# Conditioned FFN on one core: merged matrices of batches 5 and 7 built on ScalarE and VectorE, with a new call order

### Which function is being tuned?

```python
def cond(hidden_states, W, b, coeff, mask):          # 8 batches of 128 x 512, W 512 x 512
    output = jnp.einsum('bsi,oi->bso', hidden_states, W) + b
    sign = (2 * mask - 1).astype(hidden_states.dtype)    # mask 8 x 512 x 512, int32
    diff = jnp.einsum('bsi,bio->bso', hidden_states, sign)
    return output + diff * coeff[:, None, None]

def ffn(x, W_gate, W_up, W_down):                    # D = 512, F = 1376
    return (silu(x @ W_gate.T) * (x @ W_up.T)) @ W_down.T

x + ffn(cond(x, W, b, coeff, mask), W_gate, W_up, W_down)
```

### What does the change do?

In batches 5 and 7 the merged matrix is formed as (W - c) + 2c*mask. ScalarE writes W - c into the tile that later holds M's high part, and VectorE multiplies the integer mask by 2c and adds it; GpSimd's four sign passes of these batches are gone. Two tiny VectorE operations prepare -c and 2c. The call lists of all five engines are ordered anew; the cut below shows the parts of the order at the start, around transpose 5 and at the start of the down projection. GpSimd's gate_lo(1) stays, now after gate_lo(0).

```diff
--- before.py
+++ after.py
+LESS_C = (5, 7)
...
+        neg_c = at("neg_c", [P, B], o_small + 544)
+        two_c = at("two_c", [P, B], o_small + 576)
...
+        w_less = [at(f"w_less{s}", [P, KT, D], o_raw + 16384 * s) for s in range(2)]
...
         @block.sync
             load_x(0)
+            load_x(1)
             load_w(2)
             load_w(3)
-            load_x(1)
+            load_x(3)
+            load_mask(0)
+            load_coeff()
+            load_bias()
             load_x(2)
-            load_gate(0)
-            load_mask(0)
-            load_bias()
-            load_coeff()
+            load_mask(2)
             load_mask(1)
             load_x(4)
...
         @block.gpsimd
             make_sign(4, 1)
-            sign_in_place(5, 0)
-            sign_in_place(5, 1)
-            gate_lo(1)
-            sign_in_place(7, 0)
-            sign_in_place(7, 1)
             make_sign(6, 1)
...
         @block.scalar
+            def less_c(b, i):
+                a.wait_ge(s_coeff, 2)
+                for k in (2 * i, 2 * i + 1):
+                    a.wait_ge(s_w_in[k], 16)
+                if b - 2 in M_TYPE or b - 2 >= BH:
+                    a.wait_ge(s_h, b - 1)
+                nc.scalar.activation(w_less[b % 2][:, 2 * i:2 * i + 2, :], w[:, 2 * i:2 * i + 2, :], ACT.Identity,
+                                     bias=neg_c[:, b:b + 1]).then_inc(s_sg[b % 2][i], 1)
...
+            split_w(0)
             split_x(0)
-            split_w(0)
+            split_x(1)
             split_w(1)
             split_w(2)
             split_w(3)
-            split_x(1)
...
         @block.vector
+            def scale_coeff():
+                v.wait_ge(s_coeff_in, 16)
+                nc.vector.tensor_scalar(neg_c[:, :], coeff[:, :], -1.0, None, ALU.mult).then_inc(s_coeff, 1)
+                nc.vector.tensor_scalar(two_c[:, :], coeff[:, :], 2.0, None, ALU.mult).then_inc(s_coeff, 1)
...
             def make_m(b, i):
                 v.wait_ge(s_sg[b % 2][i], nth(b))
+                if b in LESS_C:
+                    v.wait_ge(s_mask_in[MASK_SLOT[b]][i], 16 * turn(b))
+                    tiles = mask_of(b)[:, 2 * i:2 * i + 2, :]
+                    nc.vector.scalar_tensor_tensor(
+                        out=tiles.bitcast(f32), in0=tiles, scalar=two_c[:, b:b + 1],
+                        in1=w_less[b % 2][:, 2 * i:2 * i + 2, :], op0=ALU.mult,
+                        op1=ALU.add).then_inc(s_m[b % 2][i], 1)
+                    return
...
             def t1(n):
                 v.wait_ge(s_af0lo, n + 1)
+                v.wait_ge(s_act_b, 2 * n + 1)
...
             t_sums(4)
-            make_sign(6, 0)
             gate_lo(3)
+            make_m(7, 0)
+            t_low(4)
+            make_m(7, 1)
             evacuate_h(5)
+            split_x(7)
             gate_lo(4)
-            t_low(4)
...
+            act_b(10)
             t1(4)
+            form_lo(1)
             down_t2()
-            form_lo(1)
...
         @block.tensor
             project_w(0)
             project_w(1)
+            project_sign(0)
             project_w(2)
-            project_sign(0)
+            project_w(3)
             project_sign(1)
             transpose_h(0)
-            project_w(3)
...
+            p2(2)
             project_w(6)
-            p2(2)
+            transpose_h(5)
             p1(4)
-            transpose_h(5)
+            p2(3)
             project_sign(6)
...
             p3(10)
+            down_first(0, 1)
+            down_first(0, 2)
+            down_first(1, 2)
+            down_first(1, 3)
             down_first(0, 3)
-            down_first(1, 1)
-            down_first(1, 2)
             down_first(0, 4)
-            down_first(1, 3)
             down_first(1, 4)
             down(1, 0)
```

More of the change, by code:

```diff
@@ L168, in build @@
         s_xhi, s_xlo = sem("s_xhi"), sem("s_xlo")
+        s_coeff = sem("s_coeff")
         s_sg, s_m, s_mhi = ([[sem(f"{n}{r}_{i}") for i in range(2)] for r in range(2)] for n in ("s_sg", "s_m", "s_mhi"))
@@ L240, in _ @@
             load_x(0)
+            load_x(1)
             load_w(2)
             load_w(3)
-            load_x(1)
+            load_x(3)
+            load_mask(0)
+            load_coeff()
+            load_bias()
             load_x(2)
-            load_gate(0)
-            load_mask(0)
-            load_bias()
-            load_coeff()
+            load_mask(2)
             load_mask(1)
             load_x(4)
-            load_x(3)
-            load_mask(2)
             load_mask(3)
+            load_gate(0)
+            load_gate(1)
+            load_x(5)
             load_mask(4)
             load_mask(5)
-            load_gate(1)
+            load_gate(2)
+            load_mask(6)
             load_x(6)
-            load_gate(2)
-            load_x(5)
-            load_mask(6)
             load_gate(3)
             load_gate(4)
+            load_x(7)
             load_mask(7)
-            load_x(7)
             load_gate(5)
+            load_gate(7)
             load_gate(6)
+            load_gate(8)
+            load_raw(0)
             load_raw(1)
-            load_gate(7)
-            load_raw(0)
-            load_gate(8)
+            load_gate(10)
             load_gate(9)
-            load_gate(10)
             load_raw(2)
@@ L372, in _ @@
             make_sign(1, 1)
-            gate_lo(0)
             make_sign(2, 1)
             make_sign(3, 1)
+            gate_lo(0)
+            gate_lo(1)
             make_sign(4, 1)
-            sign_in_place(5, 0)
-            sign_in_place(5, 1)
-            gate_lo(1)
-            sign_in_place(7, 0)
-            sign_in_place(7, 1)
             make_sign(6, 1)
             s1(0)
+            s3(0)
             s2(0)
-            s3(0)
+            s4(0)
+            s3(1)
             s1(1)
             s2(1)
-            s4(0)
             s4(1)
-            s3(1)
             s1(2)
+            s2(2)
+            s4(2)
             s3(2)
@@ L394, in _ @@
             s3(3)
-            s2(2)
-            s4(2)
             s2(3)
@@ L400, in _ @@
             s2(4)
+            s3(4)
             s4(4)
-            s3(4)
-            ds(0)
-            s3(5)
             s1(5)
@@ L407, in _ @@
             s4(5)
+            s3(5)
             s1(6)
+            s3(6)
             s2(6)
-            s3(6)
             s4(6)
+            s1(7)
             s3(7)
-            s1(7)
+            ds(0)
             s2(7)
@@ L416, in _ @@
             s4(7)
+            s3(8)
             s2(8)
-            ds(1)
-            s3(8)
             s4(8)
@@ L422, in _ @@
             s1(9)
+            ds(1)
             s2(9)
             s4(9)
+            ds(2)
             s3(10)
@@ L427, in _ @@
             s2(10)
-            ds(2)
             s4(10)
@@ L601, in _ @@
             split_x(4)
+            less_c(5, 0)
+            split_hT(0)
             gate_hi(0)
-            split_hT(0)
             split_hT(1)
+            gate_hi(1)
+            split_x(5)
             split_hT(2)
             split_hT(3)
-            gate_hi(1)
+            gate_hi(2)
             m_high(5, 0)
             keep_p1(0)
-            split_x(5)
-            gate_hi(2)
+            less_c(5, 1)
+            keep_p1(1)
+            split_x(6)
+            m_high(5, 1)
             take_hT(4)
-            m_high(5, 1)
+            keep_p1(2)
             gate_hi(3)
-            split_x(6)
-            keep_p1(1)
+            silu_a(0)
+            less_c(7, 0)
+            t_high(4)
+            less_c(7, 1)
+            split_x(7)
             gate_hi(4)
-            t_high(4)
-            silu_a(0)
-            keep_p1(2)
+            silu_a(1)
+            m_high(7, 0)
             keep_p1(3)
-            silu_a(1)
             gate_hi(5)
-            m_high(7, 0)
             take_hT(5)
-            split_x(7)
             m_high(7, 1)
             keep_p1(4)
+            t_high(5)
             silu_a(2)
             gate_hi(6)
-            t_high(5)
+            gate_hi(7)
             keep_p1(5)
             silu_a(3)
-            gate_hi(7)
             take_hT(6)
+            gate_hi(8)
+            t_high(6)
+            keep_p1(6)
+            keep_p1(7)
             silu_a(4)
[L637 to L641, removed]
             weights_hi(0)
             gate_hi(9)
+            silu_a(5)
             silu_a(6)
+            keep_p1(8)
             take_hT(7)
@@ L647, in _ @@
             silu_a(7)
-            keep_p1(8)
+            seed(0)
             keep_p1(9)
+            t_high(7)
             keep_p1(10)
-            t_high(7)
+            weights_hi(1)
             silu_a(8)
-            seed(0)
-            weights_hi(1)
             silu_a(9)
+            take_u2(0)
             silu_a(10)
-            take_u2(0)
             seed(1)
             take_u4(0)
+            gate_b(0)
+            seed(2)
             take_u2(1)
             weights_hi(2)
+            af0_hi(0)
             take_u4(1)
```

(227 more changed lines are left out.)

### What does the profiler show before the change?

How to read it: one execution, slowest core, us unless ns; L and a number is a source line. 1 busy time by engine, 2 the same in 40 slices (tenths; PEclk the granted TensorE clock), 3 DMA queues, 4 the chain that set the end, 5 groups by cost and what they waited for, 6 DMA issues and landing times.

```text
span 206.7 us, 2517 instructions
## 1 busy us (share of the span) xinstructions
PE 200.9 (97%) x896; PEld 164.6 (80%) x896; DVE 154.0 (75%) x172; ACT 107.0 (52%) x146; POOL 72.3 (35%) x69
## 2 busy tenths in 40 slices
PE   7899999999999999999999999999999999999994
PEld 5478889888888888888888888887886888888882
DVE  0656598989998764565939399489999994879931
ACT  3603238566867782565475445358358656346000
POOL 2223554053076025249961997590600000000000
PEclk9999999999999999999999999999999999999999
DMA  5999998470731039441203112100000000000252
GB/s 146 390 355 413 361 281 285 119 263 34 231 125 51 0 113 442 209 128 76 89 16 128 75 57 75 74 0 2 2 0 3 0 0 0 0 3 0 101 224 80
DMA packets 8940, 25.59 MB, mean 124 GB/s; under 512 B 1120, under 2 KB 1376, under 8 KB 8800
## 3 DMA queue, kind: packets, MB, share of 16 engines
q1 hardware_dynamic: 8496, 24.78, 33.7%
q10 hardware_dynamic: 432, 0.66, 0.9%
HBM read 23.33 MB, written 2.10 MB: 123 GB/s over the span
## 4 chain that ended last, share of the span: by engine, by line
PE 92%; DMA 3%; DVE 3%; issue 1%; DVEq 0%; ACT 0%; ACTq 0%
PE q L1100 74%; DMA w<-w_dram 3%; PE q L1115 3%; PE q L1109 3%; PE q L1128 3%; PE q L1129 3%; PE q L1112 3%; PE q L1158 2%; DVE af_lo L881 1%; DVE t L898 1%; PE q L1143 1%; PE q L1147 1%; PE q L1142 1%; DVEq L24 0%; ACT w_hi L444 0%
## 5 line engine op out<-in xcount | busy, mean ns | idle before, releaser
L1100 PE MATMUL q<-ft_hi,w_hi 128*128 128x512 f32 x110 | 34.0, 390 | 0.0
L1100 PE MATMUL q<-ft_hi,w_lo 128*128 128x512 f32 x110 | 33.9, 389 | 0.0
L1100 PE MATMUL q<-ft_lo,w_hi 128*128 128x512 f32 x110 | 33.9, 389 | 0.0
L827 DVE TENSOR_TENSOR w_lo<-s_raw,w_hi 128x1280 fp32r<-128x1280 f32 x11 | 18.7, 1703 | 8.3 <-ACT w_hi L510 8.3
L1100 PEld LDWEIGHTS q<-ft_hi,w_hi 128*128 128x128 f32 x110 | 20.6, 188 | 4.6 <-ACT u L515 0.4
L1100 PEld LDWEIGHTS q<-ft_hi,w_lo 128*128 128x128 f32 x110 | 20.7, 188 | 4.3
L1100 PEld LDWEIGHTS q<-ft_lo,w_hi 128*128 128x128 f32 x110 | 20.7, 188 | 4.3
L333 POOL TENSOR_TENSOR s_raw<-s_raw 128x256 f32<-128x256 f32 x11 | 11.5, 1046 | 29.9 <-DMA s_raw<-gate_up_dram 29.9
L510 ACT CAST w_hi<-s_raw 128x1280 fp32r<-128x1280 f32 x11 | 14.0, 1269 | 12.7 <-PE q L1100 10.8
L1100 PE MATMUL q<-af_lo,df_hi 128*128 128x512 f32 x70 | 19.6, 391 | 0.5 <-DVE af_lo L881 0.5
L1100 PE MATMUL q<-af_hi,df_lo 128*128 128x512 f32 x70 | 19.5, 389 | 0.0
(11 more groups left out here) (118 smaller groups left out, 409.1 us busy)
## 6 DMA issues: line engine op xcount, KB each, us to landing
mask<-mask_dram SPq DMA_DIRECT2D x16, 512.0 KB, 7.9
s_raw<-gate_up_dram SPq DMA_DIRECT2D x11, 512.0 KB, 3.4
g_raw<-gate_up_dram SPq DMA_DIRECT2D x11, 256.0 KB, 2.9
d_raw<-down_dram SPq DMA_DIRECT2D x1, 2816.0 KB, 9.6
xT<-xT_dram SPq DMA_DIRECT2D x8, 256.0 KB, 6.5
yT_dram<-y SPq DMA_DIRECT2D x7, 256.0 KB, 2.1
w<-w_dram ACTq DMA_DIRECT2D x2, 256.0 KB, 5.0
w<-w_dram SPq DMA_DIRECT2D x2, 256.0 KB, 5.8
```

Source lines behind the costliest of these rows:

```text
L827: nc.vector.tensor_tensor(w5_lo[:, c % 2, :, :, :], s_raw[c % 2][:, 3:8, :, :], w5_hi[:, c % 2, :, :, :].bitcast(f32), ALU.subtract).then_ ...
L1100: return nc.tensor.matmul(out, stationary, moving, start=start, stop=True, skip_group_check=True)
```

### How long did it take before?

| | before |
|---|---|
| median of 3 runs | 209.48 us (208.61 to 209.57) |
| profiled execution, its own time | 208.5 us |
| its span in the trace | 206.7 us |
| PE busy | 200.9 us (97%) |
| DVE busy | 154.0 us (75%) |
| ACT busy | 107.0 us (52%) |
| POOL busy | 72.3 us (35%) |
| chain that ended last | PE 92%, DMA 3%, DVE 3%, issue 1% |
| granted TensorE clock | 1.00 of full |

### What did the forecast say?

The prediction took TensorE, nearly full, to bound the kernel. Its terms, -0.5 + 0.3 + 0.2 + 0.2 = +0.2 us on 209.48 us, gave about 209.6 us, range 208.5 to 211.0 us.

### Did it help?

Run time went up by 1.2%.

| | before | after |
|---|---|---|
| median of 20 runs | 208.59 us (207.96 to 209.93) | 211.84 us (209.24 to 213.46) |
| ratio to before, 95% interval | | 1.0119 [1.0097, 1.0141] |
| profiled execution, its own time | 208.5 us | 212.36 us |
| its span in the trace | 206.7 us | 210.6 us |
| PE busy | 200.9 us | 201.8 us |

The change is slower by 1.2%, about 2.5 us. The ratio leaves out the seven executions of the change of 212.49 us and more, in which the mean granted clock of TensorE was 0.990 to 0.992 of full, so it is smaller than the quotient of the two medians (1.0156). The profiled execution (212.36 us) is longer than the median; its 3.9 us of extra span show where time can go, while the 2.5 us of the ratio are less.

A forecast was written before the change was run, and what follows sets the result against it.

The forecast's parts named there:

- TensorE bounds the kernel, and at most about 1.5 us can come back: Whole kernel: TensorE is busy 200.9 of 206.7 us; only its last two waits, about 1.5 us, can be regained.
- The merged matrices' arithmetic is worth nothing by itself: Batches 5 and 7: removing four GpSimd sign passes, 1.06 us in the row shown, gains nothing, GpSimd being off the path.
- At the start, x1 ahead of w2 and w3 and its cast ahead of w1 cost 0.3 us: Kernel start: each cast costs a slot of about 0.5 us of the three-cast row on which TensorE waited; +0.3 us.
- Around 40 to 48 us the merged matrices and transpose 5 of h hang on longer ScalarE and VectorE queues, 0.2 us expected: Around 40 to 48 us: longer queues against counted margins of 0.3 to 0.7 us; +0.2 us expected.
- The strongest way to the other side: Transpose 5 waits for evacuate_h(5) behind make_m(7, 1); with the start adds 2 us: 211.5 us; slower by over 0.5%: 0.25.
- GpSimd was taken as off the path: Whole kernel: GpSimd's removed sign passes were counted as worth nothing; no term was given to the product stage.
- VectorE's low part ahead of its t2 sum frees 0.5 us: Down projection, at 153 us: form_lo(1) goes first and seven down_first calls cover it, so TensorE's af_lo wait goes; -0.5 us.
- a PSUM copy (copy_a_to_b(0)) with one call less to hide behind costs 0.2 us: Down projection: copy_a_to_b(0) has only one down_first call left to hide behind; +0.2 us.

### Why the prediction missed

The forecast was 209.6 us, no change that counts, with a range of 208.5 to 211.0 us; measured were 211.84 us and a ratio of 1.0119 [1.0097, 1.0141]. The main cause of the loss is two placements in the new lists, not the new arithmetic. x2, the input of batch 2, is loaded behind the coefficients and the bias, which starves TensorE near 15 us; and GpSimd's 2.94 us sum ds(0), of two quarters of the down weights, is placed where it starts together with a VectorE pass that TensorE needs (w_lo, the low part of a chunk's weights; 0.01 us apart in one trace, 0.37 us ahead of it in another). Moving x2's load alone ahead of the two took back 1.65 us, cutting ds(0) alone 1.8 us, both together 3.5 us, to 207.75 us. The full work with x2's load moved and ds(0) exchanged with the next call took 207.89 us, 0.23% [0.07, 0.40] under the kernel before.

Point by point:

- *TensorE bounds the kernel, and at most about 1.5 us can come back.* Right. With both placements mended the gain is 0.5 us by the ratio (207.89 us beside 208.46 us).
- *The merged matrices' arithmetic is worth nothing by itself.* Right: alone, in the old lists, it measured 1.0014 [0.9994, 1.0034].
- *At the start, x1 ahead of w2 and w3 and its cast ahead of w1 cost 0.3 us.* Wrong, and it was the first failing step: the prediction looked only at the first ten microseconds and had no term for x2. TensorE did wait 0.8 us for w's high part there, but it had waited 1.0 us before the change too, and batch 1's product with W was done 0.28 us earlier than before. The price came at 15 us: x2 had moved from ahead of the masks to behind mask 0, coefficients and bias, and came at 15.90 us for a call that was due at 15.05; 2.0 us were lost in starts, and with x2 loaded ahead of the coefficients both waits for it went.
- *Around 40 to 48 us the merged matrices and transpose 5 of h hang on longer ScalarE and VectorE queues, 0.2 us expected.* Mis-sized: TensorE has no wait at all there in any run. The strongest way to the other side, transpose 5 held up behind the second half of batch 7's matrix, was put at 211.5 us: nearly the right time, for a wrong reason, so by luck.
- *The product stage, 77 to 153 us, was given no term, and GpSimd was taken as off the path.* This is the second failing step. GpSimd is off the path as a producer, yet it stopped VectorE: the w_lo pass took 4.29 us instead of 1.49 us, and TensorE's starts slipped by 2.3 us.
- *In the down projection, VectorE's low part ahead of its t2 sum frees 0.5 us; a PSUM copy (copy_a_to_b(0)) with one call less to hide behind costs 0.2 us.* Right in mechanism and near in size: 0.65 us and 0.23 us in starts.

So the sum was a loss of 0.2 us where the ratio gives 2.5 us and the profiled pair 3.84 us: the terms at 15 us (2.0 us) and at 113 us (2.3 us) were missing, and the two small ones at 0 to 10 us and at 40 to 48 us, put at 0.3 and 0.2 us, came out at -0.28 and 0. The forecast was added to 209.48 us, the median of three executions; over 20 executions the kernel before takes 208.59 us. So 0.9 us of the forecast time came from the starting number and not from the change.

### What carries over to other kernels?

When loads are put in a new order, write for every load the time at which its first reader is due and the bytes and odd transfers (tiny or spread ones) that stand ahead; a check of those that moved forward says nothing of those that moved back. When a GpSimd call moves, look for what VectorE does in the same stretch, even if nobody waits for the GpSimd result: a GpSimd call that reads SBUF and starts together with a VectorE pass with both operands in SBUF can add nearly its whole length to it (2.8 us of 2.94 us here). That costs only where TensorE has no slack: in the kernel before, a w_lo pass took 2.27 us beside the second of GpSimd's wide sums, and TensorE did not wait. Exchanging two neighbouring calls can take the loss away.

### What did the runs show of the hardware?

VectorE and GpSimd did not share in this case, they took turns. A 128x1280 VectorE subtraction of two SBUF operands, 1.49 us as a rule, took 4.29 us with a 2.94 us GpSimd sum beside it, and 3.93 us when the sum had a start of 0.37 us; when VectorE was waiting first, it took 1.93 us and the sum 4.20 us. In the first of these, the trace of the change, the two starts are 0.01 us apart, too close to say from it who was first. VectorE's passes with one operand in PSUM ran on beside GpSimd: with ds(0) exchanged with the next call, the passes act (L873), c (L869) and q (L864) took 0.68 us each beside it, while a pass of the same size with both operands in SBUF (L879) took 1.65 us: ds(0) ended at 114.45 us, and with 0.68 us of its own work it would end at 115.13 us; it ended at 113.36 + 1.65 = 115.01 us.

The Trainium skill, page "SBUF — State Buffer", section "SBUF: two separate sides", calls the port pair of the two engines "an exclusive lock, not a bandwidth split" that a VectorE instruction with two SBUF inputs takes against a GpSimd one that reads SBUF. The traces agree: with x2 first, ds(0)'s 2.96 us from 109.15 us plus w_lo's 1.49 us end at about 113.6 us, and w_lo ended at 109.52 + 3.93 = 113.45 us.

Whether ds(0) catches the pass depends on tenths of a microsecond, and the time spreads where it can: the change ran from 209.24 to 213.46 us and the kernel with x2 first from 207.44 to 211.58 us, but with ds(0) cut as well from 207.53 to 207.97 us. The longest executions differ in one thing more. Nine of the 20 of the change (212.06 to 213.46 us) and two of the ten with x2 first (211.54 and 211.58 us) have a mean granted TensorE clock of 0.990 to 0.992 of full, where all others of these kernels have 0.998 or more, as have the 44 executions of the kernel before that were taken beside the experiments and all of the kernels with ds(0) cut or exchanged. So a lower clock goes with part of the spread. None of these executions was traced, so what lowered the clock, and whether every long one is a collision, is not shown.

The transfer rate fell to 185 GB/s from 10 to 12 us where coefficients and bias followed mask 0. Which of the two lowers it, if either does, was not tried.
